# A four-layer graph network: layer 1 with a one-pass edge sum, scores split into a linear and a relu part, and leaky relu on GpSimd

**Trace summary.** One profiled execution on the slowest core, in us unless ns is written; L12 is line 12 of the kernel. 1 busy time (PEld: TensorE's weight loads), 2 busy tenths in 40 slices (PEclk: granted clock), 3 DMA queues, 4 the chain that ended last, 5 costly groups with the idle time before them and its releaser, 6 DMA issues. The chain is left out here.

```text
span 1440.6 us, 29223 instructions
## 1 busy us (share of the span) xinstructions
PE 1335.4 (93%) x9775; PEld 1117.2 (78%) x9834; DVE 1150.7 (80%) x2223; ACT 923.1 (64%) x2474; POOL 321.7 (22%) x579
## 2 busy tenths in 40 slices
PE   7984999999999999999999975999999999999867
PEld 6873666888888888888888874888888888888766
DVE  5875788787888878788787644698989898999967
ACT  5763666555555555555655212788888888888745
POOL 2012443233222232222322000000100010001176
PEclk9997999999999999999999998999999999999979
DMA  5302768988888888888888774987888788877244
GB/s 148 90 23 87 275 259 308 340 315 304 322 323 313 322 299 325 320 311 322 299 325 317 263 256 168 364 285 268 272 276 275 269 273 276 277 267 269 88 118 118
DMA packets 137592, 371.92 MB, mean 258 GB/s; under 512 B 12896, under 2 KB 71904, under 8 KB 137440
## 3 DMA queue, kind: packets, MB, share of 16 engines
q1 hardware_dynamic: 137440, 370.00, 72.6%
HBM read 233.64 MB, written 136.31 MB: 257 GB/s over the span
## 5 line engine op out<-in xcount | busy, mean ns | idle before, releaser
L1159 PE MATMUL wide<-W2c,c_h 128*128 128x128 f32 x1280 | 174.4, 275 | 3.1 <-issue 0.2
L749 PE MATMUL wide<-b_vv,put_w 128*128 128x512 f32 (+1 forms) x384 | 170.4, 525 | 4.2 <-DVE b_vv L928 4.0
L1159 PEld LDWEIGHTS wide<-W2c,c_h 128*128 128x128 f32 x1280 | 170.9, 194 | 3.4
L771 PE MATMUL bank<-b_wt,b_SITl 128*128 128x136 f32 x1280 | 160.1, 280 | 11.3 <-DVE b_wt L979 11.3
L771 PEld LDWEIGHTS bank<-b_wt,b_SITl 128*128 128x128 f32 x1280 | 156.4, 190 | 17.8 <-DVE b_wt L979 13.7
L979 DVE TENSOR_TENSOR b_wt<-bank,b_aT 128x512 f32<-128x512 f32 (+1 forms) x192 | 103.7, 596 | 77.7 <-PE bank L796 77.4
L928 DVE TENSOR_TENSOR b_vv<-duo,b_vv 128x512 f32<-128x512 f32 (+1 forms) x192 | 109.4, 597 | 55.1 <-ACT b_vv L851 54.3
L1289 DVE TENSOR_REDUCE c_var<-c_ysq 128x4 f32<-128x512 f32 (+1 forms) x192 | 113.4, 591 | 46.7 <-ACT c_ysq L1218 46.6
L1130 POOL TENSOR_SCALAR c_bb<-bet,deg 128x128 f32<-128x128 f32 x64 | 50.5, 806 | 416.9 <-DVE c_res L1349 416.9
L851 ACT ACTIVATE b_vv<-duo 128x512 f32<-128x512 f32 (+1 forms) x192 | 101.1, 526 | 48.2 <-PE duo L509 48.1
L1211 ACT ACTIVATE c_h<-bank,b1c 128x512 f32<-128x512 f32 (+1 forms) x192 | 118.8, 619 | 14.2 <-PE bank L1149 11.0
(11 more groups left out here) (227 smaller groups left out, 3309.9 us busy)
## 6 DMA issues: line engine op xcount, KB each, us to landing
si_d<-b_SI SPq DMA_DIRECT2D x64, 640.0 KB, 3.0
sj_d<-b_SJ SPq DMA_DIRECT2D x64, 640.0 KB, 4.1
sit_d<-b_SIT SPq DMA_DIRECT2D x64, 640.0 KB, 5.3
b_SJl<-sj_d SPq DMA_DIRECT2D x64, 640.0 KB, 5.8
b_SITl<-sit_d SPq DMA_DIRECT2D x64, 640.0 KB, 6.0
c_SJ<-sj_d SPq DMA_DIRECT2D x64, 640.0 KB, 5.1
c_SI<-si_d SPq DMA_DIRECT2D x64, 640.0 KB, 6.5
c_SIT<-sit_d SPq DMA_DIRECT2D x64, 640.0 KB, 4.0
```

The source lines that it names most:

```text
L749: pe.matmul(out, e.put_w[:, pos, :], vv[:, (pos + k) % 2, 0:width(k)], start=False, stop=(pos == R - 1)).then_inc(e_mm, 1)
L771: d = pe.matmul(ring[1][:, 0:W], SITl[:, ob, j, :], wt[:, ob, j, :], start=(j == 0), stop=(j == TILES - 1))
L1159: d = pe.matmul(bY[k][:, a:a + P], h[:, k, a:a + P], e.W2c[:, :], start=False, stop=(j == last))
```

**Starting point.**

| what | value |
|---|---|
| time, median of 3 runs | 1443.3 us (1441.15 to 1445.49) |
| the profiled execution's span | 1440.6 us |
| TensorE (PE) busy | 1335.4 us, 93% |
| VectorE (DVE) busy | 1150.7 us, 80% |
| ScalarE (ACT) busy | 923.1 us, 64% |
| GpSimd (POOL) busy | 321.7 us, 22% |

**Computes.**

```python
# x: [64, 128, 128], adj: [64, 128, 128] of 0 and 1, about 6% ones plus the diagonal
g_l = (h @ W_l.T).reshape(b, n, 8, 16)
g_r = (h @ W_r.T).reshape(b, n, 8, 16)
g_sum = g_r[:, :, None, :, :] + g_l[:, None, :, :, :]
e = jnp.einsum('bijhf,f->bijh', jax.nn.leaky_relu(g_sum, 0.2), w_attn)
e = e * mask
e = jnp.where(mask == 0, -jnp.inf, e)
a = jax.nn.softmax(e, axis=2)
attn_res = jnp.einsum('bijh,bjhf->bihf', a, g_r)
out = jax.nn.leaky_relu(attn_res.reshape(b, n, 128), 0.2)
x = _layernorm(x + out)
```

**Patch.** Three groups of edits. First, the edge sum: ScalarE rounds `wt` to the 32-bit type that TensorE multiplies in one pass (`wh[..., 0, :]`), VectorE writes the rest `wt - hi` beside it, and each tile's product is one of 272 columns instead of an f32 product of 136; the two halves of the result are added on GpSimd. Second, the scores: leaky relu(u) is written as 0.2 u + 0.8 relu(u). The linear part becomes a product of SJ with 8 extra columns of the projection (`put_b`, written by GpSimd for each graph), the relu part is split into `rh` and `rl`, each multiplied with `put_w`, whose 64 upper columns now hold the low part of the weights instead of the marks; the marks are made once in `prepare`, stored, and read from memory. The selection of SI is one TENSOR_SCALAR on a distance. Third, GpSimd takes leaky relu and the join with the layer's input. The second stage's edge sum runs one step later, and there is one step more.

```diff
+                pool.tensor_scalar(hw[:, :], e.hsel[:, :], e.wcol[:, 0:1], SLOPE, ALU.mult, ALU.mult).then_inc(hw_ok, 1)
+                q.add(pool.tensor_scalar(ws[:, :], e.hsel[:, :], e.wcol[:, 0:1], 1.0 - SLOPE, ALU.mult, ALU.mult))
+                q.wait()
+                q.add(pool.tensor_copy(whi[:, :], ws[:, :]))
+                q.wait()
+                q.add(pool.tensor_tensor(wlo[:, :], ws[:, :], whi[:, :].bitcast(F32), ALU.subtract))
+                q.wait()
                 for k in range(8):
-                    q.add(pool.tensor_scalar(e.put_w[:, k, HEADS * k:HEADS * (k + 1)], e.hsel[:, :], e.wcol[:, 0:1], 1.0,
-                                             ALU.mult, ALU.mult))
-                    q.add(pool.tensor_copy(e.put_m[:, k, H + HEADS * k:H + HEADS * (k + 1)],
-                                           mk[:, :].broadcast_to([P, HEADS])))
+                    q.add(pool.tensor_copy(e.put_w[:, k, HEADS * k:HEADS * (k + 1)], whi[:, :].bitcast(F32)))
+                    q.add(pool.tensor_copy(e.put_w[:, k, H + HEADS * k:H + HEADS * (k + 1)], wlo[:, :].bitcast(F32)))
...
+                pe.wait_ge(hot_ok, 2)
+                for g in range(B):
+                    half, col = g // HALF_B, LOW * (g % HALF_B)
+                    d = pe.matmul(e.wide[2 * half * LOW:2 * half * LOW + ECAP // LOW, col:col + LOW], hotA[:, g, :],
+                                  hotB[:, g, :], start=True, stop=True)
+                d.then_inc(spot_mm, 1)
...
+                q.add(v.tensor_copy(parts[:, 0, :], e.close[:, :]))
+                q.wait()
+                q.add(v.tensor_scalar(parts[:, 1, :], parts[:, 0, :], 5, None, ALU.logical_shift_right))
+                q.add(v.tensor_scalar(parts[:, 2, :], parts[:, 0, :], LOW - 1, None, ALU.bitwise_and))
+                q.wait()
+                q.add(v.tensor_scalar(digits[:, :, :], parts[:, 1:3, :], 1.0, None, ALU.add))
+                q.wait()
+                for hot, k, count in ((hotA, 0, ECAP // LOW), (hotB, 1, LOW)):
+                    v.tensor_tensor(hot[:, :, :], e.number1[:, 0:count].unsqueeze(1).broadcast_to([P, B, count]),
+                                    digits[:, k, :].unsqueeze(2).broadcast_to([P, B, count]), ALU.is_equal).then_inc(hot_ok, 1)
+                v.wait_ge(hot_ok, 2)
+                q.add(v.tensor_tensor(e.unmid[:, :], e.unmid[:, :], e.first[:, :], ALU.subtract))
...
-    act.activation(s.after[:, :], e.number1[:, :], ACT.Relu, bias=e.unfirst[:, bass.ds(n, 1)]).then_inc(s.after_ok, 1)
+    act.activation(s.away[:, :], e.number1[:, :], ACT.Abs, bias=e.unmid[:, bass.ds(n, 1)]).then_inc(s.after_ok, 1)
...
-    v.scalar_tensor_tensor(s.SI[:, pos % 4, :], e.number1[:, :], e.end[:, bass.ds(n, 1)], s.after[:, :],
-                           ALU.is_le, ALU.min).then_inc(s.si_ok, 1)
+    v.tensor_scalar(s.SI[:, pos % 4, :], s.away[:, :], e.half[:, bass.ds(n, 1)], None, ALU.is_le).then_inc(s.si_ok, 1)
...
-                for n in range(B):
+                z = Steps(pool, seq_o)
+                for n in range(B + LAG + 3):
                     b = n % 2
+                    i = (n - LAG - 5) // Q
+                    if n >= LAG + 5 and n % Q == (LAG + 5) % Q and i < B // Q:
+                        pool.wait_ge(os_ok, Q * i + Q)
+                        if i > 0:
+                            pool.wait_ge(res_ok, i)
+                        pool.tensor_tensor(tot[:, :, :], os[:, i % 2, :, 0, :], os[:, i % 2, :, 1, :], ALU.add).then_inc(tot_ok, 1)
+                    i = (n - LAG - 6) // Q
+                    if n >= LAG + 6 and n % Q == (LAG + 6) % Q and i < B // Q:
+                        pool.wait_ge(res_ok, i + 1)
+                        z.add(pool.tensor_scalar(bent[:, :, :], s.res[:, :, :], 0.0, SLOPE, ALU.min, ALU.mult))
+                        z.add(pool.tensor_scalar(s.res[:, :, :], s.res[:, :, :], 0.0, 1.0, ALU.max, ALU.mult))
+                        z.wait()
+                        z.add(pool.tensor_tensor(s.res[:, :, :], s.res[:, :, :], bent[:, :, :], ALU.add))
+                        z.wait()
+                        pool.tensor_tensor(s.res[:, :, :], s.res[:, :, :], e.cur[:, Q * i:Q * i + Q, :], ALU.add).then_inc(own_ok, 1)
+                    if n >= B:
+                        continue
                     pool.wait_ge(s.hi_ok, 2 * n + 2)
+                    pool.wait_ge(s.lo_ok, n + 1)
+                    if n >= R:
+                        pool.wait_ge(e_mm, 3 * (n - R) + 3)
+                    k = HEADS * (n % R)
+                    pool.tensor_copy(put_b[:, n % R, k:k + HEADS], s.hi[:, 2 * P:].bitcast(F32)).then_inc(put_ok, 1)
+                    pool.tensor_copy(put_b[:, n % R, H + k:H + k + HEADS], s.lo[:, 2 * P:].bitcast(F32)).then_inc(put_ok, 1)
                     if n >= 2:
...
-                        pe.matmul(out, e.put_w[:, pos, :], vv[:, (pos + k) % 2, 0:width(k)], start=False,
+                        pe.matmul(out, e.put_w[:, pos, :], rh[:, (pos + k) % 2, 0:width(k)], start=False, stop=False)
+                        pe.matmul(out, e.put_w[:, pos, :], rl[:, (pos + k) % 2, 0:width(k)], start=False,
                                   stop=(pos == R - 1)).then_inc(e_mm, 1)
...
-                    def mark_rows():
+                    def column_terms():
+                        pe.wait_ge(put_ok, 2 * n + 2)
                         if pos == 0 and n > 0:
                             pe.wait_ge(es_ok, K)
                         for k in range(CHUNKS):
-                            pe.matmul(bE[:, chunk(k)], e.put_m[:, pos, :], s.SI[:, pos % 4, chunk(k)], start=(pos == 0), stop=False)
+                            pe.matmul(bE[:, chunk(k)], put_b[:, pos, :], s.SJ[:, pos % s.slots, chunk(k)],
+                                      start=(pos == 0), stop=False)
...
-                        pe.wait_ge(w_ok, 3 * o + 3)
-                        pe.wait_ge(wa_ok, o + 1)
+                        pe.wait_ge(wl_ok, o + 1)
+                        pe.wait_ge(w_ok, 3 * min(m, B))
+                        if o > 0:
+                            pe.wait_ge(os_ok, o)
                         pe.wait_ge(sit_in[ob], 16 * (o // 2 + 1))
                         if A:
                             pe.wait_ge(s.sit_ok, 3 * n + 1)
                         for j in range(TILES):
-                            d = pe.matmul(ring[1][:, 0:W], SITl[:, ob, j, :], wt[:, ob, j, :],
+                            d = pe.matmul(ring[1][:, 0:2 * W], SITl[:, ob, j, :], wh[:, ob, j, :, :],
                                           start=(j == 0), stop=(j == TILES - 1))
                         d.then_inc(o_mm, 1)
...
-                        act.mul(vv[:, (pos + k) % 2, 0:width(k)], pair_bank(pos, k)[:, 0:width(k)], SLOPE).then_inc(t_ok, 1)
+                        act.activation(rh[:, (pos + k) % 2, 0:width(k)], pair_bank(pos, k)[:, 0:width(k)],
+                                       ACT.Relu).then_inc(t_ok, 1)
...
-                        act.copy(es[:, :], bE[:, 0:ECAP]).then_inc(es_ok, 1)
+                            act.wait_ge(at_mm, 2 * K - 2)
+                        act.copy(top[:, :], bE[H:2 * H, 0:ECAP]).then_inc(low_ok, 1)
+                    if weighted(n - 1, inner):
+                        act.wait_ge(w_ok, 3 * m)
+                        act.wait_ge(wa_ok, m)
+                        if inner or m >= 3:
+                            act.wait_ge(o_mm, m - 2)
+                        act.copy(wh[:, 1 - mb, :, 0, :], wt[:, :, :]).then_inc(wh_ok, 1)
                     if O:
                         act.wait_ge(o_mm, o + 1)
                         if o % Q == 0 and o >= 2 * Q:
-                            act.wait_ge(s.cen_ok, o // Q - 1)
-                        act.copy(os[:, (o // Q) % 2, o % Q, :], ring[1][:, 0:W]).then_inc(os_ok, 1)
+                            act.wait_ge(tot_ok, o // Q - 1)
+                        act.copy(os[:, (o // Q) % 2, o % Q, :, :],
+                                 ring[1][:, 0:2 * W].rearrange("p (a f) -> p a f", f=W)).then_inc(os_ok, 1)
...
-                        v.tensor_tensor(vv[:, b, 0:w], bU[b][:, 0:w], vv[:, b, 0:w], ALU.max).then_inc(v_ok, 1)
-
-                    z = Steps(v, seq_z, 5 * (K - 1))
+                        v.scalar_tensor_tensor(rl[:, b, 0:w], bU[b][:, 0:w], 0.0, rh[:, b, 0:w].bitcast(F32),
+                                               ALU.max, ALU.subtract).then_inc(v_ok, 1)
...
+                        v.wait_ge(wh_ok, m)
+                        v.tensor_tensor(wh[:, 1 - mb, :, 1, :], wt[:, :, :], wh[:, 1 - mb, :, 0, :].bitcast(F32),
+                                        ALU.subtract).then_inc(wl_ok, 1)
                     if soft(n, 0):
+                        v.wait_ge(low_ok, K)
+                        v.tensor_tensor(es[:, :], bE[0:H, 0:ECAP], top[:, :], ALU.add).then_inc(es_ok, 1)
+                    if soft(n, 1):
+                        z.n = 0
                         v.wait_ge(es_ok, K)
                         v.wait_ge(pad_ok, 2)
```

(145 more changed lines are left out.)

71 lines of the change are left out of this document (37 added, 34 removed).

**After the run.** The kernel now needs 12.5% more time.

The kernel takes 1623.3 us (1618.12 to 1625.9), against 1443.7 us for the kernel before: ratio 1.125, 95% interval 1.1215 to 1.1278, 180 us slower. The span of the profiled execution is 1616.3 us.

What follows compares the result with a forecast made beforehand. VectorE was to become the bound at 9.8 us busy per graph, with TensorE stalled for put_b every fourth step. 1443 - 20 + 95 + 18 = 1536, taken as 1525 us for shorter regular steps; range 1455 to 1575.

Steps and rivals of the forecast that it cites:

- The mechanism that it named: Layer 1, every fourth step: TensorE waits for put_b, which GpSimd writes behind VectorE's normalised block and four operations; about +95 us.
- the cost of one such stall: Layer 1, every fourth step from 20 to 60: 8 to 9 us more, 11 times, about +95 us.
- the gain in the other steps: Layer 1, regular steps: 10.9 us per graph, giving back about 20 us over some 40 graphs and the filling.
- The moment of VectorE's block: Layer 1, stalled steps: VectorE's normalised block would come 10 us into the step.
- GpSimd's four operations: GpSimd behind VectorE's block: four operations of 512 columns, about 5 us in all, between 2 and 8.
- VectorE's busy time: Layer 1: VectorE goes from 9.3 to 9.8 us busy per graph and becomes the bound.
- the idle time beside it: Layer 1, VectorE: the new chain of copy, subtraction and scaling adds about 1 us of waits, 10.9 us per regular graph.
- the 2.2 us per graph of the prediction: TensorE in layer 1: about 1.25 us less edge sum and 1 us less scores, from 11.1 to about 8.9 us.
- the subtraction: VectorE, per graph in layer 1: a new subtraction of 1,360 columns costs about 1.57 us.
- the selection as a TENSOR_SCALAR: VectorE, per graph in layer 1: the selection loses 0.7 us, running like the 418 ns TENSOR_SCALAR.
- the preparation and the tail: Outside the steps: the preparation grows by about 12 us, the tail by 6; together +18 us in the sum.
- The rival by which the ordinary steps run at TensorE's own 8.9 us: Layer 1: regular steps near 8.9 us (-100 us), a stall only 4 us (+45 us), about 1405 us; chance of faster 0.11.

**Why the prediction was right and wrong.**

The prediction said slower, at 1525 us, with a range up to 1575. It came out slower, at 1623.3 us, beyond the range. The mechanism that it named, TensorE standing in every fourth step until GpSimd has written `put_b`, is the main cause. Three terms of its sum failed: the cost of one such stall (+45 us), a second kind of stall that it left out (+19 us), and the gain in the other steps (about 30 us that did not come). A step here is the time from the start of VectorE's split for one graph to that for the next.

**The main cause.** GpSimd copies the eight extra columns of graph n into `put_b`, and TensorE needs them in the middle of step n. In every fourth step GpSimd's program first waits for VectorE's normalised block of the same step and does leaky relu and the join on it. TensorE then stands for 10.8 to 11.0 us. With those copies, and the pieces of g_r behind them, placed ahead of the work on the block and nothing else changed, the kernel took 1493.2 us: 130 of the 180 us are gone.

**The cost of one stall was mis-sized.** The prediction took 8 to 9 us for each of eleven steps, about 95 us. They cost 12.8 us each, 140 us. The moment of VectorE's block, 10 us into the step, came out as forecast; the other parts were short. GpSimd's four operations took 6.4 us, not 5: the two with scalars 1.92 us each, the two additions 1.26. The copies into `put_b` and the gaps, 0.6 us, had no term. Without the three operations of leaky relu, 5.1 us, the kernel took 1562.6 us, 61 us less. In six of the eleven steps TensorE came to the column terms (its products with `put_b`) 6.0 us into the step, not 6.4 as before the change; the edge sum ahead of them had become shorter. So in these it stood for 10.0 + 6.9 - 6.0 = 10.9 us where the forecast's own terms give 8.6. And the prediction had no term for the clock: it was granted at the half while TensorE stood and for most of the 7 us behind it, by an estimate 1.3 us per stall. The Trainium skill, "TensorE: Matmul & The Clock Gate", "Part 1: The HAM clock gate", says that the array's clock is only ever full or half and depends on how busy TensorE has been lately; the windows of one long step agree, at 0.50 while TensorE stood and 1.00 in the next step.

**A second stall was missed.** Six steps took 14.3 us for 11.1, 19 us in all, and the prediction had no term for them. GpSimd's sum of the two halves of the edge sum stands ahead of `put_b` there, and TensorE waited 2.8 us. The place of the sum is not all of it: the steps of graphs 23, 31, 39, 47 and 55 have the same sum in the same place, and with a wait of 1.6 us they take 11.8 us. The six differ in that VectorE runs a scan just then. The scan took 2.6 us for 1.5, and GpSimd's first copy into `put_b` 1.39 us for 0.18; each ran beside an operation of the other engine. The six steps stayed at 14.3 us when leaky relu and the join went back to VectorE (1517.1 us), and with `put_b` ahead of the sum they still took 12.4 to 13.2 us. How the 19 us divide between the order and the two engines slowing each other is open.

**The gain in the ordinary steps did not come.** The prediction gave back about 20 us over some 40 steps and the filling, from 11.1 to 10.9 us per step, and leaned further, to 1525 us for a sum of 1536, on steps nearer to VectorE's busy time. From graph 17 on, the steps that were not stalled took 10.9 to 12.1 us, on average 11.4 for 11.3 before; only the filling gained 3 us. VectorE's busy time in these 29 steps, 278.3 us or 9.6 us per graph, came out near the forecast 9.8; the idle time beside it was mis-sized, 1.8 us per step where 1.1 was allowed. TensorE's work shrank (the edge sum from 160.1 to 94.7 us), but by less than the 2.2 us per graph of the prediction: in the same steps it was busy for 11.3 us per graph before and 9.9 after, not 8.9.

That VectorE's chain took over is shown with GpSimd's order turned round: the subtraction for the low half of the attention weights cut from 1,360 columns to 136 took another 69 us, to 1424.2 us, 19 us below the kernel before. So nine tenths of the subtraction cost 69 us, more than the 50 us (3.3%) by which the kernel with the right order and the whole subtraction is slower than before. Whether the one-pass edge sum as a whole gains or loses was not measured, since no run took it out alone.

**Sizes that came out near:** the selection as a TENSOR_SCALAR took 0.88 us for 1.54 (0.66 us less, 0.7 forecast), the subtraction 1.58 us for 1.57 forecast, the preparation and the tail grew by 8.6 and 8.7 us where 12 and 6 were forecast. The rival by which the ordinary steps run at TensorE's own 8.9 us did not occur in any run; the shortest steady steps were 9.9 us, with the order turned round, with and without nine tenths of the subtraction. Nor did a stall cost only 4 us.

Of the 50 us that remain with the order turned round, its profiled execution (56 us longer than that of the kernel before) has 8 us in the preparation, 12 after the last split, 39 in the 50 steps and 3 less in the filling. Open is how the 39 us divide between the subtraction, TensorE's waits for VectorE's sum of the two halves of the scores (12.5 us in this kernel) and VectorE and GpSimd slowing each other.

**What to carry to other kernels.**

An engine that runs one program in a fixed order makes everything behind a wait as late as that wait, whatever its share of busy time. Here GpSimd was busy 26% of the span, and the order of its work cost 130 us. Before work is moved to an idle engine, list what of that engine's program others wait for in the same step, put it ahead of the moved work, and only then count the durations. And work taken off the full engine is worth the difference to the next chain, not its own time: in the steps that were not stalled TensorE was busy for 1.4 us less per graph and they became no shorter, while nine tenths of VectorE's new subtraction, 1.3 us of its time, were worth 1.3 us per step.

**What the runs showed of the hardware.**

Operations of VectorE with two inputs in SBUF and operations of GpSimd took longer where they overlapped. The timeline of the kernel after, in the step of graph 35:

```profile
549.17 1.58 DVE L1060 TENSOR_TENSOR b_wh<-b_wt,b_wh 128x1360 fp32r<-128x1360 f32 x1 [0.52 <-ACT b_wh L979]
549.50 2.44 POOL L790 TENSOR_TENSOR b_tot<-b_os 128x544 f32<-128x544 f32 x1 [13.37 <-ACT b_os L984]
550.66 2.62 DVE L1051 TENSOR_TENSOR_SCAN b_top<-b_mark,b_top 64x640 f32<-64x640 f32 x1
...
551.88 1.39 POOL L807 CAST b_put_b<-b_hi 128x8 fp32r<-128x8 f32 x1
...
553.46 0.85 PE L853 MATMUL wide<-b_SJ,b_put_b 128*128 128x512 f32 x3 [2.80 <-POOL b_put_b L808]
```

The sum of the halves took 2.44 us here and 1.34 at its shortest in the run with GpSimd's order turned round; it seems to begin only when VectorE's subtraction ends at 550.75. The scan behind it took 2.62 us for a median of 1.54, as if it had begun when GpSimd ended at 551.94. The copy of 8 columns behind it, 0.18 us at its shortest, took 1.39 and ended with the scan. The Trainium skill, "SBUF — State Buffer", section "SBUF: two separate sides", describes an exclusive lock on the port pair that the two engines share, held for a whole instruction, also where VectorE's operation has two SBUF inputs and GpSimd's reads SBUF. These rows agree with it; no run took the overlap away.

The same pair met with GpSimd's order turned round, in the step of graph 19 (13.2 us), where `put_b` was long written. There VectorE's scaling `wt` came late by it, and TensorE waited for that:

```profile
309.99 2.47 POOL L809 TENSOR_TENSOR b_tot<-b_os 128x544 f32<-128x544 f32 x1 [1.25 <-ACT b_os L983]
...
311.15 2.65 DVE L1050 TENSOR_TENSOR_SCAN b_top<-b_mark,b_top 64x640 f32<-64x640 f32 x1
...
314.53 1.51 PE L518 MATMUL bank<-b_SI,b_C 128*128 128x512 f32 x3 [1.71 <-DVE b_wt L1096]
```

On GpSimd an operation with two scalars on 512 columns took 1.92 us and the addition of two tiles of the same size 1.26 us, with VectorE idle beside both (569 to 576 us of the step of graph 36 above).
